# Last-layer and category weights held in DRAM as ready high and low parts, and an earlier place for the second half's modulator activation

## The diff under test

In the first block, beside the FFN groups, each of the five last-layer matrices and the second row's category matrix is loaded a half at a time into `trace`, split by POOL into `c_hi` and `c_lo`, and both parts are stored in DRAM (`pre_hi`, `pre_lo`); the first row's category matrix is stored from its slot. Later each matrix is loaded as two ready parts straight into w_hi and w_lo: Wsoma and Wg's x half in quarters while the last FFN group runs, the others whole. POOL splits nothing in the last layer any more. The next block's first expert weights are loaded right after the last FFN group's splits. The subtraction x_lo goes from POOL to DVE. The second half's h1 activation (`hidden(1)` on ACT, `hidden_rest(1)` on DVE) goes amid the first half's trace steps, and DVE's `low_rank_weights` behind `gated(1)`. Block 0 is written out of the loops on every engine.

```diff
             def cat_weight(cat):
                 matrix(2, t["W0"][bass.ds(cat, 1), :, :].rearrange("a k n -> (a k) n"))
+
+            def split_part(src, which, half, n, wait_n):
+                if wait_n is not None:
+                    sp.wait_ge(part_split, wait_n)
+                sp.dma_start(trace[:, :, :], src).then_inc(part_loaded, ONE_DMA)
+                at = slice(2 * half, 2 * half + 2)
+                sp.wait_ge(part_split, n + 1)
+                for pre, staged in ((pre_hi, c_hi), (pre_lo, c_lo)):
+                    sp.dma_start(pre[which if isinstance(which, slice) else bass.ds(which, 1), :, at, :].rearrange("a p k n -> (a p) k n"),
+                                 staged[:, at, :].bitcast(F32)).then_inc(part_stored, ONE_DMA)
+
+            def whole(slot, which, loaded):
+                for pre, w in ((pre_hi, w_hi), (pre_lo, w_lo)):
+                    sp.dma_start(w[slot][:, :, :].bitcast(F32), pre[which, :, :, :]).then_inc(loaded, ONE_DMA)
...
             sp.wait_ge(cat_split, KT)
+            for pre, w in ((pre_hi, w_hi), (pre_lo, w_lo)):
+                sp.dma_start(pre[PRE, :, :, :], w[2][:, :, :].bitcast(F32)).then_inc(cat_stored, ONE_DMA)
             expert_part(2, expert, 0)
...
-                sp.wait_ge(up_split, blk * SET_SPLITS + NG * KT)
-                matrix(0, t["WsomaT"])
-                matrix(1, t["WgT"][0:D, :])
-                sp.wait_ge(down_split, blk * SET_SPLITS + NG * KT)
-                matrix(2, t["WgT"][D:2 * D, :])
-                sp.wait_ge(up_split, blk * SET_SPLITS + SETS * KT)
-                matrix(0, t["WtempT"])
-                matrix(1, t["WoutT"])
+
+                if isinstance(blk, int) and blk == 0:
+                    for g in range(1, GROUPS):
+                        expert_loads(g)
+                        part_pair(g, lambda half: t["L3T"][g - 1, half * 2 * P:(half + 1) * 2 * P, :].rearrange("(k p) n -> p k n", p=P))
+                    for g in range(0, GROUPS):
+                        shared_loads(g)
+                        if g + GROUPS <= PRE:
+                            part_pair(g + GROUPS, lambda half: t["L3T"][g + GROUPS - 1, half * 2 * P:(half + 1) * 2 * P, :].rearrange("(k p) n -> p k n", p=P))
+                        elif g + GROUPS == PRE + 1:
+                            cat = load_id(0, 1, 63)
+                            for half in range(2):
+                                split_part(t["W0"][bass.ds(cat, 1), half * 2 * P:(half + 1) * 2 * P, :].rearrange("a (k p) n -> p (a k) n", p=P),
+                                           slice(PRE + 1, PRE + 2), half, 2 * PRE + half, 2 * PRE + half if half else None)
+                    sp.wait_ge(part_stored, UNITS * 2 * ONE_DMA)
+                    sp.wait_ge(cat_stored, 2 * ONE_DMA)
+                else:
...
+                for i in range(KT):
+                    sp.wait_ge(l_done, last_steps + (KT + i + 1))
+                    for pre, w in ((pre_hi, w_hi), (pre_lo, w_lo)):
+                        sp.dma_start(quarter(w[1], i).bitcast(F32), pre[WGX, :, :, i * P:(i + 1) * P]).then_inc(wgx_loaded, ONE_DMA)
+                    sp.wait_ge(h_done, last_steps + (KT + i + 1))
+                    for pre, w in ((pre_hi, w_hi), (pre_lo, w_lo)):
+                        sp.dma_start(quarter(w[0], i).bitcast(F32), pre[SOMA, :, :, i * P:(i + 1) * P]).then_inc(soma_loaded, ONE_DMA)
+                sp.wait_ge(out_done, last_steps * KT + STEPS * KT)
+                whole(2, CTXW, ctxw_loaded)
                 if nxt:
                     row1, j1 = row_of(blk + 1)
                     cat, lang, expert1 = load_id(0, row1, 63), load_id(1, row1, 3), load_id(2, row1, 4)
-                    sp.wait_ge(down_split, blk * SET_SPLITS + SETS * KT)
-                    cat_weight(cat)
+                    sp.wait_ge(up_split, blk * SET_SPLITS + NG * KT)
+                    expert_part(0, expert1, 0)
+                    expert_part(1, expert1, 0)
+                    sp.wait_ge(down_split, blk * SET_SPLITS + NG * KT)
+                    expert_part(2, expert1, 0)
                     sp.wait_ge(y_ready, blk * (HV * KT) + HV * KT)
...
                     load_cond(cat, lang)
                     sp.wait_ge(ctx_lo_ready, blk * (HV * KT) + HV * KT)
                     load_x(0, row1, j1)
-                    sp.wait_ge(temp_split, blk * KT + KT)
-                    expert_part(0, expert1, 0)
-                    sp.wait_ge(wout_split, blk * KT + KT)
-                    expert_part(1, expert1, 0)
-                    sp.wait_ge(cat_split, blk * KT + 2 * KT)
-                    expert_part(2, expert1, 0)
+                sp.wait_ge(soma_done, blk * (HV * KT) + HV * KT)
+                whole(0, TEMP, temp_loaded)
+                sp.wait_ge(wgx_done, blk * HV + HV)
+                whole(1, WOUT, wout_loaded)
+                if nxt:
+                    sp.wait_ge(wg_done, blk * (HV * KT) + HV * KT)
+                    for pre, w in ((pre_hi, w_hi), (pre_lo, w_lo)):
+                        sp.dma_start(w[2][:, :, :].bitcast(F32),
+                                     pre[bass.ds(row1 + PRE, 1), :, :, :].rearrange("a p k n -> (a p) k n")).then_inc(cat_loaded, ONE_DMA)
                     sp.wait_ge(tp_lo_ready, blk * (HV * KT) + HV * KT)
                     load_x(1, row1, j1)
...
-            def x_lo(h, blk):
-                pool.wait_ge(x_hi_ready, blk * HV + h + 1)
-                pool.tensor_tensor(half(z_lo, h), xs(h), half(z_hi, h).bitcast(F32), ALU.subtract).then_inc(x_lo_ready, 1)
...
+            def part(g, half):
+
+                n = (g - 1) * 2 + half
+                pool.wait_ge(part_loaded, (n + 1) * ONE_DMA)
+                if g == PRE + 1:
+                    for kk in range(2):
+                        at = (2 * half + kk) * P
+                        diag = trace[:, kk, at:at + P]
+                        pool.tensor_tensor(diag, diag, ident[:, :], ALU.add).then_inc(cat_diag, 1)
+                    pool.wait_ge(cat_diag, KT + 2 * half + 2)
+                if n >= 2:
+                    pool.wait_ge(part_stored, (n - 1) * 2 * ONE_DMA)
+                at = slice(2 * half, 2 * half + 2)
+                pool.tensor_tensor(c_hi[:, at, :], trace[:, :, :], ones_col[:, :].unsqueeze(2).broadcast_to([P, 2, D]), ALU.mult).then_inc(part_hi, 1)
+                pool.wait_ge(part_hi, n + 1)
+                pool.tensor_tensor(c_lo[:, at, :], trace[:, :, :], c_hi[:, at, :].bitcast(F32), ALU.subtract).then_inc(part_split, 1)
...
-                pool.wait_ge(raw_loaded[0], blk * (SLOT_LOADS * ONE_DMA) + SLOT_LOADS * ONE_DMA)
-                pool.wait_ge(soma_done, blk * (HV * KT) + HV * KT)
-                for i in range(KT):
-                    split([0], i, blk, TEMP_AT + i, temp_split)
-
-                pool.wait_ge(raw_loaded[1], blk * (SLOT_LOADS * ONE_DMA) + SLOT_LOADS * ONE_DMA)
-                pool.wait_ge(wgx_done, blk * HV + HV)
-                for i in range(KT):
-                    split([1], i, blk, WOUT_AT + i, wout_split)
-                if nxt:
-                    pool.wait_ge(wg_done, blk * (HV * KT) + HV * KT)
-                    cat_weight(blk + 1)
-                    x_lo(0, blk + 1)
+                if isinstance(blk, int) and blk == 0:
+                    for g in range(1, NG):
+                        if g <= PRE + 1:
+                            part(g, 0)
+                            part(g, 1)
+                        refill(g)
...
+
                 for i in range(TT):
                     inverse_std(blk * (HV * TT) + i, i)
                 if nxt:
-                    x_lo(1, blk + 1)
...
-                        pe.wait_ge(temp_split, blk * KT + KT)
+                        pe.wait_ge(temp_loaded, blk * (2 * ONE_DMA) + 2 * ONE_DMA)
...
                     pe.wait_ge(tp_lo_ready, per_tile + (h + 1) * KT)
...
                 soma(1)
+                hidden(1)
                 temporal_part(0, 2)
                 temporal_part(0, 3)
                 z2_beta(0)
-                hidden(1)
                 gates(1)
                 modulations(1)
                 temp_gate(0, 0)
...
+            def x_lo(h, blk):
+                dve.wait_ge(x_hi_ready, blk * HV + h + 1)
+                dve.tensor_tensor(half(z_lo, h), xs(h), half(z_hi, h).bitcast(F32), ALU.subtract).then_inc(x_lo_ready, 1)
...
                 contexts(1)
                 hidden_rest(0)
                 gated(0)
                 context_rest(1)
                 traces(0, 0)
-                for m in range(1, KT):
-                    traces(0, m, lambda: temporal_rest(0, m - 1))
+                traces(0, 1, lambda: temporal_rest(0, 0))
+                trace_inputs(0, 2)
+                hidden_rest(1)
+                trace_scans(0, 2)
+                temporal_rest(0, 1)
+                trace_sum(0, 2)
+                traces(0, 3, lambda: temporal_rest(0, 2))
                 temporal_rest(0, KT - 1)
+                gated(1)
                 if nxt:
```

(128 more changed lines are left out.)

## What the kernel has to compute

```python
x = x + L0(x)      # x @ W0[cat] + b0[cat]
x = x + L1(x)      # (x @ A[lang].T) @ B[lang].T + emb[lang]
x = x + L2(x)      # two gated FFNs (one expert, one shared), mixed by softmax(relu(token0 @ g0) @ g1)
x = x + L3(x):
    ctx   = causal_ema(x, tau_ctx)                       # scan along time
    wg    = sigmoid([x, ctx] @ Wg.T + bg)
    h1    = gelu(x @ Wn1.T + bn1)
    mod   = 0.5 + sigmoid(h1 @ Wn2.T + bn2)              # the modulator, two channels d
    trace = causal_ema(x * wg * mod[d], tau[d])          # d = 0, 1
    temporal = sum_d trace[d] * softmax(blend)[d]
    out   = (gelu(x @ Wsoma.T + bsoma) * sigmoid(temporal @ Wtemp.T + btemp)) @ Wout.T
    L3    = layernorm(out) * gamma + beta
```

## Baseline

| | before |
|---|---|
| time, median of 3 runs | 2832.63 us (2831.79 to 2835.19) |
| span of the profiled execution | 2829.4 us |
| PE busy | 2723.2 us (96%) |
| DVE busy | 1220.2 us (43%) |
| ACT busy | 617.0 us (22%) |
| POOL busy | 1281.2 us (45%) |
| DMA, mean over the span | 54 GB/s |

### Profiler output for the unedited kernel

The page is one execution under the profiler, slowest core; times in us unless marked ns, Lnnn a source line. Parts: engine busy times, 40 slices in busy tenths (PEclk is TensorE's granted clock), DMA queues, the critical chain, the costliest instruction groups (busy, mean ns, idle before and its releaser), DMA issues. The chain is left out here.

```text
span 2829.4 us, 32312 instructions
## 1 busy us (share of the span) xinstructions
PE 2723.2 (96%) x11960; PEld 2241.9 (79%) x11960; DVE 1220.2 (43%) x1592; ACT 617.0 (22%) x940; POOL 1281.2 (45%) x1027
## 2 busy tenths in 40 slices
PE   7999999997999999999799999999979999999997
PEld 5888888876788888887588888887858888888776
DVE  4222322479522322248952222224885222222487
ACT  3111111142411111114331111112332111111233
POOL 6444444435544444443454444444336444444530
PEclk9999999998999999999999999999989999999998
DMA  4111111111311111111131111111112111111100
GB/s 160 60 45 44 45 44 44 45 63 45 120 45 45 44 45 44 44 45 65 51 113 45 45 44 45 44 44 59 64 60 90 45 45 44 44 45 68 52 1 30
DMA packets 82250, 153.61 MB, mean 54 GB/s; under 512 B 7414, under 2 KB 7926, under 8 KB 82166
## 3 DMA queue, kind: packets, MB, share of 16 engines
q1 hardware_dynamic: 82166, 152.49, 15.2%
HBM read 144.09 MB, written 8.39 MB: 54 GB/s over the span
## 5 line engine op out<-in xcount | busy, mean ns | idle before, releaser
L356 POOL TENSOR_TENSOR w_hi_a<-raw_a,ones_col 128x512 fp32r<-128x512 f32 x160 | 178.6, 1116 | 1190.3 <-PE ps L469 1177.9
L1062 DVE TENSOR_TENSOR prod<-ps,act 128x512 f32<-128x512 f32 x256 | 176.7, 690 | 1044.0 <-PE ps L469 941.7
L467 PE MATMUL ps<-z_hi,w_lo_a 128*128 128x512 f32 x1280 | 505.1, 395 | 25.2 <-DVE z_lo L1174 10.9
L468 PE MATMUL ps<-z_lo,w_hi_a 128*128 128x512 f32 x1280 | 503.2, 393 | 0.0
L469 PE MATMUL ps<-z_hi,w_hi_a 128*128 128x512 f32 x1280 | 502.6, 393 | 0.0
L467 PE MATMUL ps<-z_hi,w_lo_b 128*128 128x512 f32 x1152 | 448.6, 389 | 0.0
L468 PE MATMUL ps<-z_lo,w_hi_b 128*128 128x512 f32 x1152 | 448.2, 389 | 0.0
L469 PE MATMUL ps<-z_hi,w_hi_b 128*128 128x512 f32 x1152 | 448.1, 389 | 0.0
L467 PE MATMUL ps<-p_hi,w_lo_c 128*128 128x512 f32 x1024 | 399.2, 390 | 0.0
L469 PE MATMUL ps<-p_hi,w_hi_c 128*128 128x512 f32 x1024 | 398.5, 389 | 0.0
L468 PE MATMUL ps<-p_lo,w_hi_c 128*128 128x512 f32 x1024 | 398.4, 389 | 0.0
(11 more groups left out here) (148 smaller groups left out, 3283.5 us busy)
## 6 DMA issues: line engine op xcount, KB each, us to landing
raw_b<-Wi_in SPq DMA_DIRECT2D x16, 1024.0 KB, 7.3
raw_a<-Wi_in SPq DMA_DIRECT2D x16, 1024.0 KB, 5.1
raw_c<-Wo_in SPq DMA_DIRECT2D x16, 1024.0 KB, 5.0
raw_a<-sWi_in SPq DMA_DIRECT2D x16, 1024.0 KB, 5.1
raw_b<-sWi_in SPq DMA_DIRECT2D x16, 1024.0 KB, 7.3
raw_c<-sWo_in SPq DMA_DIRECT2D x16, 1024.0 KB, 5.0
wide<-xT_in SPq DMA_DIRECT2D x8, 1024.0 KB, 5.8
wide<-g_in SPq DMA_DIRECT2D x4, 2048.0 KB, 10.0
```

Of the source, the lines that this page charges most:

```text
L356: ins = pool.tensor_tensor(part(w_hi, s), part(raw, s), ones, ALU.mult)
L467: pe.matmul(dst, w[1], v[0], start=first, stop=False)
L468: pe.matmul(dst, w[0], v[1], start=False, stop=False)
L1062: dve.tensor_tensor(prod[:, s % 2, :], ps[:, L_BANK + s % 2, :], act2[:, s % 2, :], ALU.mult).then_inc(p_ready, 1)
```

## A guess before measuring

TensorE, 96% busy, was taken to bound the kernel. Its idle time around the last layers was to give 9 us in each of three blocks and about 7 in the last: 34 us, so 2799 us, between 2788 and 2812.

## Timing with the edit

The edit saved 1.7% of the run time.

The changed kernel took 2786.33 us (median of 4 runs, 2784.73 to 2788.77) against 2832.29 us (4 runs) before: a ratio of 0.9833, 95% interval 0.9821 to 0.9845, 46.0 us less.

What follows compares the result with a forecast made beforehand.

Steps and rivals of the forecast that it cites:

- the first of the forecast: Whole kernel: TensorE, 96% busy, bounds it, and its idle time around each block's last layer can be won.
- the sum: Last layers of the four blocks: 9 us won in each of three and about 7 in the last, 34 us.
- the wait of 12.4 us: TensorE's longest wait for p_lo of the second half's modulator, in a last layer; claimed to leave the path.
- DVE is slow in the last layer because POOL splits at the same time: Last layer: a pair of DVE scans takes 4.22 us while POOL splits, 2.46 before; without splits all go fast.
- About 11 us kept where temporal(1) begins: Start of temporal(1) in the last layer: about 11 us of the gain is still kept there.
- DVE's second-half traces about 10 us earlier: Last layer, second half: DVE's traces start about 10 us earlier, but they set the rest.
- TensorE's waits after the change: Last layer: about 2 us for modulator activations, about 6 for u before out_rows(0); x_lo(1) gives back about 2.5.
- The first half's traces done near 652 us: Last layer, first half: DVE's traces end near 652 us, after standing some us for TensorE's h1.
- The extra splits and stores of the first block fit in slack: First block's FFN groups: POOL, about 40% busy there, takes the extra splits and stores in its slack.
- The parts arriving late, the way to the other side: Each last layer waits over 12 us anew for late ready parts, some 2845 us; chance of slower 0.03.
- The subtraction p_lo: Last layer: moved amid DVE's first-half trace steps; with faster steps, takes the 12.4 us wait off the path.

## Review

### Why the prediction was wrong

The main cause of the measured 46.0 us is that POOL no longer works beside DVE in the last layer. With the same number of multiply and subtract pairs put back on POOL, on tiles that nobody uses, the kernel took 2824.7 us against 2786.3 us for the changed one, 38.4 us more. DVE's pair of scans takes 2.46 us alone and 4.22 us beside POOL, and DVE's chain sets when TensorE may go on. What that kernel keeps over the kernel before, 9.4 us (2824.7 against 2834.1, timed together), was not isolated by a run. The traces show two places for it, which it shares with the changed kernel. TensorE's wait for the first z_lo (the low part of the layer's input) in each block, 7.3 us in all, is gone. And the subtraction x_lo(0), 4.58 us on POOL, had stretched a pair of DVE's trace inputs to 5.55 us; they now take 1.41, and DVE does the subtraction itself in 2.28.

The step that failed is the first of the forecast, that what can be won is TensorE's idle time. The idle time itself was forecast well, 34 us, and fell by 35.6. But the sum puts the time in which TensorE is busy as unchanged, and that fell by 8.0 us more for the same 11,960 matmuls. Behind the long waits TensorE ran in part at the lower of its two clock levels (1.2 instead of 2.4 GHz): in the kernel before, a matmul of 128x512 took 0.63 us just behind the wait of 12.4 us (the granted clock was 0.67 in the mean of 650 to 665 us), and 0.39 us near 705 us. The mean granted clock of the execution was 0.986 before and 0.992 after. With POOL's pairs put back the waits came back, and so did 8.9 us of busy time, at a granted clock of 0.985. With 8.0 us more the same sum gives 42 us and 2791 us, inside the range. The last 2.4 us are between the medians, 46.0 us apart, and the profiled executions, 43.6 us apart, which is within the spread of the single times (2831.8 to 2835.2 and 2784.7 to 2788.8 us).

Point by point:

- DVE is slow in the last layer because POOL splits at the same time: right (2.46 and 4.22 us for the pair of scans, and 38.4 us lost with POOL's pairs put back).
- The sum of 9 us in each of three blocks and 7 in the last: right as idle time. From the reading of the gates' weights (w_col, once in a block, just ahead of its last layer) to the next, TensorE's idle time fell by 8.8, 11.1 and 10.2 us, and from the last reading to the end by 7.1 us (22.5 before, 15.5 after); ahead of the first it rose by 1.5. In that last stretch the busy time fell by 3.5 us besides (131.5, then 128.0), at a granted clock of 0.94 before and 0.97 after, so that it gave 10.5 us and not 7.
- About 11 us kept where temporal(1) begins: right as idle time, too small as a whole. From w_col to there TensorE was idle for 20.1 us before (136.9 less 116.8 busy) and for 8.6 us after (123.2 less 114.5), 11.4 less; with 2.3 us less of busy time it begins 13.7 us earlier.
- DVE's second-half traces about 10 us earlier: right. They begin at 668.6 us before and at 658.2 us after, 10.4 us earlier (11.7 counted from w_col). In this the low-rank weights alone, for which the forecast named no shorter time, fell from 5.3 to 2.0 us.
- TensorE's waits after the change, about 2 us for the modulator's activations, about 6 for u before out_rows(0), 2.5 because the subtraction x_lo(1) now stands ahead of the next block's z tiles on DVE: right. They measured 1.8, 5.2 and 2.8 us in the first block.
- The first half's traces done near 652 us: right, 651.2 us (650.53 plus 0.69).
- The extra splits and stores of the first block fit in slack: right within 1.3 us, by which its FFN part is longer. POOL was busier there than the 40% named (272.6 of 572.4 us, 48%).
- The parts arriving late, the way to the other side: not seen. TensorE's list of waits names no load of a ready part.
- The subtraction p_lo (the low part of the modulator's h1, which TensorE needs) moved amid the trace steps, named beside the faster steps as what takes the 12.4 us off the path: this is no gain. With the new order alone the kernel before took 2833.3 us against 2834.1 (ratio 0.9999, 0.9989 to 1.0008). With the ready parts and the old order it took 2771.4 us, 15 us less than the changed kernel. The forecast saw that DVE would stand for h1 at that place, but gave the standing no price of its own: DVE stands there for 10.0 us, and the second-half traces begin at 658.2 us instead of 651.7.

The Trainium skill, "SBUF — State Buffer", section "Who interferes with whom", says that a DVE instruction with two inputs in SBUF contends with a GpSimd instruction that reads SBUF, and one with a single SBUF input outside the 2-port modes does not. The trace agrees: in the FFN groups of the kernel before, where POOL is busy with splits for nearly half of the time, the product with one input in PSUM took 677 to 693 ns in all of its 256 instructions, and the subtraction p_lo of the same shape with both inputs in SBUF took 691 to 1573 ns, 933 in the mean.

### What to carry to other kernels

Before a long DVE chain is reordered around a wait, compare the durations of one shape along it. If they nearly double where POOL is busy, the neighbour is the first suspect, and a run with work on POOL that nobody waits for settles it. Here no engine waited for POOL's splits in the last layers, and still their removal was worth some 38 us. After such a gain the order has to be judged anew: an instruction moved early to shorten a slow chain makes a fast one stand in line for its input (about 10 us in each block here, 15 us of the kernel's time). The small steps between the long ones are slowed too and belong in the sum. And when a long wait of TensorE goes, count more than the wait: here 35.6 us less idle time brought 8.0 us less busy time with it.

### What the runs showed of the hardware

Small DVE instructions suffer most beside POOL, in proportion. The carry copy of 128x2 took 0.16 us alone and 1.00 to 1.27 us between POOL's 128x512 instructions, nearly the length of one of them. Three casts of 128x64 took 0.40 us in the changed kernel and 1.72 us before. A single scan of 128x512 took 1.25 to 1.28 us in all 64 cases of the changed kernel and up to 2.3 us before. POOL pays as well: in the kernel before a multiply of 128x512 took 1.04 us in the median and up to 1.96 us beside the trace steps of the first block, the subtraction, in the slots b and c, 1.29 us in the median and up to 2.09 us.
